# Attention on one core: the loads of the head three later begin at the 12th exponential of a head

## What was changed

SyncE waits, before it issues the loads of head g + 3, for the 12th exponential of head g as well (`NM` is 64, the exponentials of a head). The wait for the slot stays, and so does all else.

```diff
 INVERT_AT = 36
+LOAD_AT = 12
...
                     if exists(g + 3):
                         if exists(g - 1):
                             sp.wait_ge(pv_done, KT * g)
+                        sp.wait_ge(exp_done, NM * g + LOAD_AT)
                         load(g + 3, (r + 3) % SLOTS)
```

## The program it belongs to

```python
    x = L0_attn_query                                  # [2, 2048, 512] float32
    mod = (_silu(L0_c) @ L0_wmod).reshape(L0_c.shape[0], 6, 1, -1)
    ...
    h = _layernorm(x, axis=-1) * (1 + ca) + sa
    x = x + ga * _L0_attn_ref(h, ...)                  # 16 heads of 32, q = k = v = projections of h
    h = _layernorm(x, axis=-1) * (1 + cb) + sb
    x = x + gb * _L0_ffn_ref(h, ...)                   # silu(h W1) * (h W3), fwht, W2

    # in _L0_attn_ref, for each of 32 (batch, head) pairs, 2048 queries and 2048 keys:
        attn = jnp.einsum('gqd,gkd->gqk', q, k) * norm
        attn = jax.nn.softmax(attn, axis=-1)
        ctx = jnp.einsum('gqk,gkd->gqd', attn, v)
```

## Where the time went without the edit

| | before |
|---|---|
| median of 3 runs | 3495.51 us (3494.49 to 3496.16) |
| profiled execution | 3497.94 us, span 3496.2 us |
| busy, share of the span | PE 92%, PEld 61%, DVE 53%, ACT 43%, POOL 41% |
| DMA, whole span | 445.35 MB, mean 127 GB/s |
| queue of the carries (software_dynamic) | 203.44 MB, 29.0% of 16 engines |
| queue of SyncE (hardware_dynamic) | 239.25 MB, 23.1% of 16 engines |
| ACT waits for a carry (prob <- DMA gsum<-prob), 420 to 2300 us | 217.8 us in 38 waits |
| DMA share, 1170 to 1180 us and 1180 to 1190 us | 1.03 and 0.84 |

### Profiler output for the unedited kernel

The page is one execution under the profiler, slowest core; times in us unless marked ns, Lnnn a source line. Parts: engine busy times, 40 slices in busy tenths (PEclk is TensorE's granted clock), DMA queues, the critical chain, the costliest instruction groups (busy, mean ns, idle before and its releaser), DMA issues. The chain is left out here.

```text
span 3496.2 us, 41554 instructions
## 1 busy us (share of the span) xinstructions
PE 3206.4 (92%) x15620; PEld 2134.7 (61%) x15620; DVE 1849.6 (53%) x3153; ACT 1519.6 (43%) x2852; POOL 1430.0 (41%) x511
## 2 busy tenths in 40 slices
PE   7999798989898989898989899897999999999998
PEld 5777454545454545444445454265888888888887
DVE  4443776767676767676767676064332233233232
ACT  3333155555555656565656566444322222222221
POOL 2231287777777777777777868100000000000000
PEclk8999699989898999998989999898999999999999
DMA  6664458676767676767677765375221121121111
GB/s 230 205 202 148 103 120 168 138 162 141 160 140 162 141 160 141 166 140 156 141 161 146 157 145 118 80 249 209 82 94 32 69 70 35 66 70 41 60 57 34
DMA packets 148632, 445.35 MB, mean 127 GB/s; under 512 B 26833, under 2 KB 44497, under 8 KB 113362
## 3 DMA queue, kind: packets, MB, share of 16 engines
q0 software_dynamic: 28448, 203.44, 29.0%
q1 hardware_dynamic: 118930, 239.25, 23.1%
q10 hardware_dynamic: 1056, 0.00, 0.0%
HBM read 166.85 MB, written 80.21 MB: 71 GB/s over the span
## 5 line engine op out<-in xcount | busy, mean ns | idle before, releaser
L1054 DVE TENSOR_REDUCE mxp<-pmax 128x1 f32<-128x512 f32 x2048 | 1253.2, 680 | 545.8 <-PE pmax L878 545.2
L1016 ACT ACTIVATE prob<-pexp 128x512 f32<-128x512 f32 x2048 | 1035.9, 620 | 727.7 <-PE pexp L923 503.7
L923 PE MATMUL pexp<-qst,kst 98*128 98x512 f32 x2048 | 838.3, 411 | 199.9 <-ACT prob L1016 199.8
L878 PE MATMUL pmax<-kst,qst 96*128 96x512 f32 x2048 | 866.3, 430 | 18.8 <-DMA v<-v_scratch 16.3
L1127 POOL TENSOR_TENSOR gsum<-gsum,prob 128x2048 f32<-128x2048 f32 x186 | 856.9, 4607 | 23.2 <-ACT prob L1016 1.5
L878 PEld LDWEIGHTS pmax<-kst,qst 96*128 96x128 f32 x2048 | 403.0, 197 | 342.4 <-DVE mxp L1054 140.3
L923 PEld LDWEIGHTS pexp<-qst,kst 98*128 98x128 f32 x2048 | 395.0, 193 | 351.6 <-ACT prob L1016 241.5
L932 PE MATMUL pctx<-prob,v 128*32 128x512 f32 x4096 | 545.2, 652 | 0.0
L1636 DVE TENSOR_TENSOR hid<-sil,pl 128x512 f32<-128x512 f32 x128 | 88.1, 688 | 638.4 <-PE pl L51 631.0
L51 PE MATMUL pg<-h2f,w 128*128 128x512 f32 x1536 | 370.8, 390 | 1.0 <-issue 1.0
L51 PE MATMUL pof<-w,gs 128*128 128x512 f32 x1536 | 370.4, 390 | 0.0
(11 more groups left out here) (118 smaller groups left out, 1669.8 us busy)
## 6 DMA issues: line engine op xcount, KB each, us to landing
gsum<-prob POOLq DMA_DIRECT2D x186, 1024.0 KB, 9.8
w<-w_scratch SPq DMA_DIRECT2D x128, 256.0 KB, 2.6
qst<-q_scratch SPq DMA_DIRECT2D x96, 256.0 KB, 12.0
kst<-k_scratch SPq DMA_DIRECT2D x96, 256.0 KB, 14.4
xin<-in_L_attn_query_dram SPq DMA_DIRECT2D x16, 1024.0 KB, 8.7
q_scratch<-obq SPq DMA_DIRECT2D x32, 512.0 KB, 5.0
k_scratch<-obq SPq DMA_DIRECT2D x32, 512.0 KB, 3.7
v_scratch<-vst SPq DMA_DIRECT2D x8, 1024.0 KB, 5.7
```

The source lines that it names most:

```text
L878: pe.matmul(pmax[:, bank, :], qst[0:KR, slot, qt * P:(qt + 1) * P], kst[0:KR, slot, kc * TOK:(kc + 1) * TOK], start=True, stop=True).then_ ...
L923: pe.matmul(pexp[:, score_bank(r, n), :], kst[:, r, kt * P:(kt + 1) * P], qst[:, r, j * TOK:(j + 1) * TOK], start=True, stop=True).then_in ...
L1016: act.activation(prob[:, kt % RING, j * TOK:(j + 1) * TOK], pexp[:, score_bank(r, n), :], ACT.Exp, scale=SCALE).then_inc(exp_done, 1)
L1054: dve.tensor_reduce(mxp[:, par, u // QJ, u % QJ:u % QJ + 1], pmax[:, bank, :], X, ALU.max).then_inc(mx_done, 1)
```

## Timing with the edit

| | before | changed |
|---|---|---|
| median | 3496.81 us (3494.49 to 3499.84, 6 runs) | 3481.72 us (3473.85 to 3486.87, 6 runs) |
| profiled execution | 3497.94 us, span 3496.2 us | 3486.3 us, span 3484.5 us |

A forecast was written before the change was run, and what follows sets the result against it. In a 58 us attention head, the stretch TensorE does not fill was taken to end with a DMA, the last carries slowed by loads. Saving 1.2 us for each of 28 heads, 34 us, gave 3462 us, range 3420 to 3498.

The forecast's parts named there:

- The direction: Whole kernel: the change makes it faster, 3462 us predicted, with a chance of 0.74 for faster.
- the wait: ScalarE's exponentials of k tiles 6 and 7 idle for late carries of the head before, 2.24 and 6.25 us in one head.
- the gain per head: Attention: the last carry's earlier landing was taken to save 1.2 us for each of 28 heads, 34 us.
- The carries get the engines alone for those 2.8 us: DMA engines near a head's beginning: loads begin 2.8 us later, and until then only carries use the engines.
- Its share for the loads: DMA engines with the queues sharing: the loads were taken to hold some third of the rate.
- nearly all of it: Carry of k tile 15: with arrival order deciding, it would gain nearly all of the 2.8 us.
- 1.1 us or less: Carry of k tile 15: its gain with the queues sharing, the loads having held some third of the rate.
- The rival of the prediction: Loads now sit squarely on the last carry and stretch it by 1 us a head, 3524 us; chance of slower 0.08.

## Review

### Why the prediction was wrong

Two words used here: a carry is one of the accumulating DMA transfers of 1 MB that hand a k tile of a head to the sums, and the context read is ScalarE's read of a finished head's result, which comes once near the beginning of each head.

**The direction held, and so did the wait.** The prediction said that ScalarE waits for the last carries of the head before, that the 1.8 MB of loads beside them make them late, and that loads which come later need not be waited for. With the loads held back until after the last carry (the wait set to the 29th exponential) the kernel took 3424.8 us beside 3493.4 us, a head 2.6 us less, and in the changed kernel the waits for carries are 205.5 us instead of 217.8. No load's own delay cost anything, not even one of 20 us. The lateness was laid wholly on the loads, though, and they are the smaller part: the last carry takes 16.5 us from issue to landing with them beside it and 10.1 without, the one before it 13.1 and 11.6.

**The term that was mis-sized is the gain per head.** The prediction took 1.2 us for each of 28 heads, 34 us. The change gave 15 us. In the traces a steady head is 0.24 us shorter (1326.4 us instead of 1331.9 for 23 heads), and the last carry lands 0.2 us sooner in the mean and 0.4 us in the median (20.9 us after the context read instead of 21.3).

**The step that failed: "The carries get the engines alone for those 2.8 us".** They had had them before the change already, but for small transfers. In a typical head before and after the change the carries' queue moves 1.43 and 1.42 MB in the first 8.7 us after the context read, SyncE's queue 0.20 MB in both, and none of it is a load: the stores of a finished head's context (256 KB) and a fetch of sums (8 KB) are ahead of the loads in the queue. In 19 of 23 heads the first load record comes 8.4 to 9.5 us after the context read in both kernels, whether SyncE issued it at 0 or at 2.8. The prediction read the time of issue as the time at which a transfer begins to take from the others. Its share for the loads was off too: it gave them a third of the rate from their issue on. They had nothing of it until their first record, and from then on more than half (SyncE's queue moved 1.67 of 2.74 MB in the 12.1 us that follow in that head).

**But the blocked queue alone isn't why the gain is small.** With the stores and the fetch issued behind the loads, the same wait delayed the first load record for real, by 3.1 us, and gave 11.3 us (3445.25 to 3433.92). With the fetch alone behind, the loads began 3.3 us sooner and the time stayed (ratio 0.9995). How early the loads start hardly matters.

**The main cause of the measured outcome** is that the DMA engines are full all the while: their share is 1.03 from the context read until the last carry has been moved (windows of 19 us, before and changed):

```profile
1109.20:1128.20 19.00, 15.21 (x79) 9.33 (x79) 14.63 (x24) 10.71 (x21) 14.34 (x4) 0.96 1.03 210
```

```profile
1107.40:1126.40 19.00, 15.20 (x79) 9.28 (x78) 14.63 (x24) 10.70 (x21) 14.26 (x4) 0.97 1.03 215
```

(The last two columns are the DMA share and GB/s.) In full engines a delay of 2.8 us frees no 2.8 us: other records take the turns, and the loads, once they come, take theirs beside the last carry as before. The last carry gains about what is left to move behind it. In the kernel before, 238 KB of a head's 1835 KB of loads were still to come when its data ended; the change left 328 KB. At the 227 KB per us that the engines moved while loads and carries took turns, 90 KB are 0.4 us, where the landing moved by 0.2 us (mean) to 0.4 us (median). Of the two prices that the prediction gave, "nearly all of it", with arrival order deciding, isn't how the queues work here: two queues with work take turns. "1.1 us or less", with the queues sharing, held, and should have stood alone, near its lower end.

That the left-over counts was tried at larger sizes. The table gives means of 23 heads, times in us; "issued" and "lands" are from the context read, "takes" is from issue to landing:

| kernel | left to move behind the last carry, KB | issued | takes | lands |
|---|---|---|---|---|
| before | 238 | 4.8 | 16.5 | 21.3 |
| the change (12th exponential) | 328 | 4.8 | 16.3 | 21.1 |
| only the fetch of the sums behind the loads | 129 | 4.9 | 16.1 | 21.0 |
| context stores and fetch behind the loads | 167 and 262 of stores | 3.9 | 15.6 | 19.5 |
| the same, with the 12th exponential | 407 and 262 of stores | 3.9 | 15.3 | 19.2 |
| 20th exponential | 1071 | 6.5 | 13.1 | 19.6 |
| 29th exponential | 1835 | 9.3 | 10.1 | 19.4 |

The large left-overs give what they should in "takes": 833 KB more are 3.7 us at 227 KB per us, and 3.4 were measured; 1597 KB more are 7.0 us, and 6.4 were measured. The small ones don't fit it closely. With the 12th exponential added to the stores and the fetch behind, 240 KB more are left over, which would be 1.1 us, and the carry takes 0.3 us less. With the fetch alone behind, 109 KB fewer are left over and the carry still takes 0.4 us less; there an 8 KB record of a load took 0.45 us in the mean instead of 0.50. What sets that cost isn't shown. So the left-over explains the large delays well; of this change it explains that the gain is small, not its exact size.

"Issued" is the other half, and it bounds what any delay of the loads can give. The last carry adds into the same sum as the carry of k tile 13, and GpSimd issues it 0.54 us after that one has landed, in 22 of 23 heads of every kernel. With the wait at the 20th exponential the kernel takes 3434.78 us, 62 us less; the last carry is issued 1.7 us later after the context read, which takes back half of what its shorter way gives. With the context stores and the fetch behind the loads, and no wait at all, it takes 3445.25 us, 48 us less; there the carry of k tile 13 lands 0.8 us sooner too.

**The rival of the prediction**, that the loads would stretch the last carry by 1 us a head (3524 us), didn't come: between the landing of the carry before and the end of the last one they moved 1025 KB instead of 1082, not more.

**Open.** Of the 11.7 us between the two traces' spans, 5.5 come from the 23 heads of the steady part and 5.2 from the first five. The last three heads, which load nothing, give 3.7 us, and 2.7 us are lost ahead of attention and behind it. So the steady heads, 0.24 us each, show less than half of the 15 us of the runs, and a single trace can't say how the rest is spread. In the last head TensorE's granted clock was 0.69 in a stretch of 10 us of the kernel before, in which ScalarE waited 2.3 us for a carry, and 1.00 in the stretch that answers to it; whether the change has a hand in that isn't shown.

### What to carry to other kernels

When a wait ends with a DMA while the DMA engines are full, don't ask when a competing transfer is issued, but how many of its bytes are still to move when the awaited one ends; about these were got out of the way. Count all bytes ahead of it, the small stores too: issuing 256 KB of stores and a 64-byte-row fetch behind the loads instead of ahead gave 48 us, three times the change itself. A delay pays once it puts a large part of the competing bytes behind the awaited transfer: with the wait at the 20th exponential 1071 of 1835 KB were left over and the gain was 62 us, at the 12th 328 KB and 15 us. Then look at what issues the awaited transfer: here it stood behind an earlier one into the same sum, and holding the loads back entirely (29th exponential) gave 69 us, little more than the 62.

### What the runs showed of the hardware that was not expected

- Two queues with work take turns record by record, at every size here (64 B, 2 KB and 8 KB). While the 128 records of 64 B of the fetch went out (3.5 to 10 us after the context read in the heads at 1051.9 and 1341.1 us), the carries moved 120 and 119 records of 8 KB; beside the 128 store records of 2 KB they moved 123 and 125. The fetch is 8 KB in all, takes 25 ns a record, and held its queue for over 6 us. The Trainium skill, DMA: Bandwidth & Descriptors, section Queues, rings and completion order, says that each DMA engine goes round robin between the queues that have work, a packet at a time, with a packet of some 9 to 17 descriptors. The turns are in this trace; the groups of 9 to 17 aren't. The records alternate one for one: those of the fetch start in sets of up to 16 every 0.61 us, as one from each of the 16 engines would, and a record of a carry takes 0.63 us.
- The issue itself is slower while other transfers are under way: SyncE took 8.7 us from the first to the last of the seven loads in the kernel before, 7.6 us with the stores and the fetch behind them, and 2.9 us when the carries were done (29th exponential, 19.89 to 22.75 us after the context read, medians).
- Full engines don't have one rate. In a typical head of the kernel before they moved 189 GB/s while the carries ran beside small records (1109.2 to 1117.9 us) and 227 GB/s once loads ran beside them (1117.9 to 1130 us).
